# Another order of TensorE's blocks within a chunk of linear attention

## The edit

The mixing moves in front of the chunk's first projection, so that it follows the sums at once. The carried part moves to right behind the next scores; the chunk's last projections and the turned weights follow it. The other engines' programs and the order in which the two shared banks are used stay as they are.

```diff
                 kv_sums(c)
+                mix(c)
                 project1(i + 1, f[0:1])
-                mix(c)
                 chunk_vk(c + 1)
                 project1(i + 1, f[1:3])
                 scores1(c + 1)
+                if c < NCH - 1:
+                    carry(c)
                 project1(i + 1, f[3:])
                 if ch == 0 and i:
                     turn_weighted(i - 1)
                 if c == NCH - 2:
                     turn_weighted(i)
-                if c < NCH - 1:
-                    carry(c)
                 for n in OUTS_OF[c]:
                     chunk_out(n)
```

## What the kernel has to compute

```python
def step(kv, inp):                      # one chunk of 128 tokens, all 16 heads, D = 64
    qi, ki, vi = inp
    scores = einsum('bhtd,bhsd->bhts', qi, ki) * mask
    o = einsum('bhts,bhsd->bhtd', scores, vi) + einsum('bhtd,bhde->bhte', qi * q_dec, kv)
    kv = blk_dec * kv + einsum('bhtd,bhte->bhde', ki * k_dec, vi)
    return kv, o
q = rope(x @ Wq.T); k = rope(x @ Wk.T); v = x @ Wv.T     # 16 heads of q, 4 of k and v
out = lightning_attention(q, k, v) @ Wo.T
x = x + out + expert_mixture(x)
```

## Where the time went without the edit

| what | before |
|---|---|
| median of 3 runs | 464.24 us (461.84 to 467.5) |
| the profiled execution's own time | 464.19 us |
| span of its profile | 462.5 us |
| TensorE busy | 408.5 us (88%) |
| VectorE busy | 341.8 us (74%) |
| ScalarE busy | 271.3 us (59%) |
| GpSimd busy | 212.2 us (46%) |
| mean granted clock of TensorE | 0.974 |
| chain that ended last, by engine | PE 51%, DVE 15%, ACT 12%, POOL 9%, issue 6%, DMA 5% |

### Its profile

One profiled execution on the slowest core, in us unless ns is written; L12 is line 12 of the kernel. 1 busy time (PEld: TensorE's weight loads), 2 busy tenths in 40 slices (PEclk: granted clock), 3 DMA queues, 4 the chain that ended last, 5 costly groups with the idle time before them and its releaser, 6 DMA issues.

```text
span 462.5 us, 11824 instructions
## 1 busy us (share of the span) xinstructions
PE 408.5 (88%) x4719; PEld 202.8 (44%) x4720; DVE 341.8 (74%) x591; ACT 271.3 (59%) x611; POOL 212.2 (46%) x315
## 2 busy tenths in 40 slices
PE   2798879899898889999988997998898999899996
PEld 1254323324242332424323234543654765477875
DVE  5867879887888898888873576598776766676641
ACT  2657467887988688887875652446742333336330
POOL 3004343616242345874212129459966736596220
PEclk9999599999999999999998798999999999999999
DMA  8563052341703020030000023022121202210000
GB/s 261 159 197 78 1 191 85 132 116 25 246 2 79 1 77 5 2 79 1 2 2 2 1 92 136 1 92 93 47 93 60 80 26 93 81 59 27 4 24 26
DMA packets 19355, 32.11 MB, mean 69 GB/s; under 512 B 2704, under 2 KB 7376, under 8 KB 18980
## 3 DMA queue, kind: packets, MB, share of 16 engines
q1 hardware_dynamic: 19300, 31.35, 21.1%
HBM read 13.32 MB, written 8.06 MB: 46 GB/s over the span
## 4 chain that ended last, share of the span: by engine, by line
PE 51%; DVE 15%; ACT 12%; POOL 9%; issue 6%; DMA 5%; SPq 3%; ACTq 0%; DVEq 0%; POOLq 0%
PE PS L765 10%; ACT prob L1575 9%; DVE pmax L1222 8%; PE PS L747 7%; PE PS L996 5%; POOL qr L1720 3%; PE PS L620 3%; DMA turned<-by_sin 2%; PE PS L969 2%; SPq L510 2%; PE PS L956 2%; DMA q_op<-mrow 2%; PE PS L883 2%; PE PS L687 2%; PE PS L635 2%
## 5 line engine op out<-in xcount | busy, mean ns | idle before, releaser
L1222 DVE TENSOR_REDUCE pmax<-PS 128x8 f32<-128x1024 f32 x144 | 171.1, 1221 | 35.0 <-PE PS L635 26.4
L1575 ACT ACTIVATE prob<-PS 128x512 f32<-128x512 f32 (+1 forms) x320 | 156.5, 563 | 51.4 <-PE PS L747 50.1
L747 PE MATMUL PS<-q_op,k_op 55*128 55x512 bf16 (+3 forms) x384 | 95.3, 338 | 11.9 <-ACT prob L1575 6.1
L1735 POOL TENSOR_SCALAR_AFFINE_SELECT prob<-prob 128x512 f32<-128x512 f32 x64 | 39.9, 635 | 132.0 <-ACT prob L1575 131.8
L620 PE MATMUL PS<-k_op,q_op 52*128 52x512 bf16 (+3 forms) x384 | 85.7, 336 | 9.0 <-DVE pmax L1222 7.0
L765 PE MATMUL PS<-prob,vaug 128*16 128x512 f32 (+3 forms) x768 | 79.8, 503 | 1.7 <-POOL prob L1735 1.5
L747 PEld LDWEIGHTS PS<-q_op,k_op 55*128 55x128 bf16 x384 | 26.3, 95 | 95.9 <-ACT prob L1575 77.2
L1781 POOL TENSOR_TENSOR xn<-state,c_sb 128x512 f32<-128x512 f32 x28 | 29.1, 1040 | 36.5 <-DVE state L1415 27.1
L1720 POOL TENSOR_TENSOR qr<-qr,turned 128x512 f32<-128x512 f32 x32 | 42.9, 1359 | 6.1 <-DMA turned<-by_sin 6.1
L1595 ACT COPY vk<-PS 128x512 f32<-128x512 f32 x16 | 9.4, 585 | 49.7 <-PE PS L894 49.7
L883 PE MATMUL PS<-xnT,w_sb 128*128 128x512 f32 x60 | 31.8, 627 | 4.0 <-DVE by_sin L1249 4.0
(11 more groups left out here) (196 smaller groups left out, 611.9 us busy)
## 6 DMA issues: line engine op xcount, KB each, us to landing
turned<-by_sin SPq DMA_DIRECT2D x80, 128.0 KB, 2.1
k_op<-k_scr SPq DMA_DIRECT2D x14, 220.0 KB
q_op<-q_scr SPq DMA_DIRECT2D x14, 208.0 KB
c_sb<-const_dram SPq DMA_DIRECT2D x1, 2060.0 KB, 7.7
w_sb<-w_dram SPq DMA_DIRECT2D x1, 1876.0 KB, 8.0
q_scr<-part_a SPq DMA_DIRECT2D x6, 256.0 KB, 3.3
k_scr<-part_a SPq DMA_DIRECT2D x6, 256.0 KB, 3.8
q_scr<-part_b SPq DMA_DIRECT2D x6, 256.0 KB, 3.4
```

Source lines behind the costliest of these rows:

```text
L747: last = mm(PS[:, ST_AT[s, h] % ST_BANKS, at:at + nn], k_op[rows, slot, h // 2, P * j:P * j + P], q_op[rows, slot, h // 2, P * i0:P * i0 + ...
L1222: vec.tensor_reduce(pmax[:, of_pair, at:at + TPS], both.rearrange("p a (b c) -> p a b c", c=P), AX.X, ALU.max).then_inc(done, 1)
L1575: sca.activation(prob[:, s % P_SLOTS, h, 0:UNIT_W[u]], PS[:, k % ST_BANKS, 0:UNIT_W[u]], ACT.Exp).then_inc(s_read, 1)
L1735: po.affine_select(out=blk, in_=blk, compare_op=ALU.is_ge, fill=0.0, base=0, pattern=[[0, GH], [1, P]], channel_multiplier=-1).then_inc(s_ ...
```

## A guess before measuring

Layer 1: TensorE busy nearly all the time, paced partly by VectorE's drains of two PSUM banks. +0.9 - 0.9 + 0.4 for each of two later spans, some 0.7 more: about +1.3 us, 465.5 us, range 461.5 to 469.5.

## On the chip

Run time stayed within half a per cent, up by 0.45%.

| what | before | after |
|---|---|---|
| median of 20 runs each | 464.19 us | 465.77 us |
| ratio, 95% interval | 1 | 1.0045 [1.0026, 1.0065] |
| the profiled execution's own time, span | 464.19, 462.5 us | 465.82, 464.1 us |
| TensorE busy | 408.5 us | 402.8 us |
| VectorE busy | 341.8 us | 343.8 us |

A forecast was written before the change was run, and what follows sets the result against it.

The forecast's parts named there:

- Fewer changes between quarter and full products: TensorE in layer 1: some 17 merged pairs, two changes of about 0.1 us each, would give 3 to 4 us.
- the later first projection delays VectorE's chain by 0.9 us: First chunk of a span: the projection starts behind the mixing, its drain heads the waits, the chunk ends about 0.9 us later.
- Where the mixing meets a late ScalarE copy: Later spans: some 0.7 us more where the mixing meets a late copy of the chunk before.
- The second chunk gives about 0.9 us back: Second chunk of a later span: about 0.9 us returned; the carried part, about 1 us, falls into TensorE's 1.73 us stall.
- A stall of about 0.6 us: Next projection into the same bank waits for a 1.3 us drain; stall about 0.6 us, third chunk loses about 0.4.
- slow case: 0.6 us stall in all nine projecting chunks, GpSimd's chain 0.9 us later in three spans, nothing given back: 472 us.
- Nothing in the first and last spans: No change in the first span, where GpSimd sets the pace, nor the last, where ScalarE's copy holds the output.

The follow-up runs named there:

- the shorter drain: Against the kernel after: the sine product of the first projection in a span's third chunk takes 64 of 512 columns; 465.65 us in a single execution.

## Review

### Why the prediction was right within its range, and where its terms were too small

It forecast 465.5 us with a range of 461.5 to 469.5; 465.77 was measured. The main cause of the outcome: the mixing's move costs more than the carried part's move returns. With the mixing moved alone the kernel took 469.40 us against 464.01 (ratio 1.0115 [1.0054, 1.0176]); with the carried part moved alone 462.97 (0.9974 [0.9942, 1.0005]); with both 1.0045. In the stretch of seven chunks from the first chunk of the second span to the third chunk of the third (chunks 4 to 10, 78.63 us before) the mixing's move alone added 4.34 us, the carried part's move alone took away 1.02, and both together added 2.56. Most of the cost sits in the first chunk of each of these spans: with both moves but the mixing put back in the first chunks, the stretch took 78.22 us and the kernel 463.48.

- **Fewer changes between quarter and full products give 3 to 4 us to TensorE.** The saving is real: a sums block held TensorE 0.91 or 0.92 us ahead of the mixing and 1.02 or 1.03 ahead of a projection. "TensorEngine Tiling (Array Packing)" of the Trainium skill, under "Key Properties", says that a change of tiling mode drains the array; the trace fits this, with about 0.11 us for this change, though no run parts a drain from the other costs of the change. It was smaller than forecast: in the seven chunks, which hold ten of the seventeen merged pairs, TensorE's busy time fell by 1.50 us, about 0.15 a pair where 0.2 was assumed. And its idle time rose there by 4.06. Engine time was saved where other engines set the pace.
- **In a span's first chunk, the later first projection delays VectorE's chain by 0.9 us.** The mechanism held: with the mixing put back in those chunks alone, they went from 14.75 and 13.83 us to 12.68 and 12.67, the lengths before. The size was too small. In the third span the chunk grew by 1.16 us: 0.86 from the later start of the drain (3.05 us into the chunk instead of 2.19), and 0.29 because a short VectorE subtraction behind it, 0.19 us before, now fell into a GpSimd product and took 0.48. The forecast had no term for that.
- **Where the mixing meets a late ScalarE copy, 0.7 us more.** In the second span's first chunk the mixing waited 0.68 us for that copy, and the chunk is 0.92 us longer than its twin in the third span (14.75 - 13.83).
- **The second chunk gives about 0.9 us back.** Measured 0.98 and 0.97, though second chunks with the same order of blocks differed by up to 0.36 us between two profiles. The carried part now runs while VectorE drains; TensorE's 1.73 us wait for the bank in the third span became 0.23.
- **A stall of about 0.6 us opens ahead of the next projection into the same bank, and costs the third chunk 0.4 us.** It opened in all nine projecting chunks, and measured 0.73 us; the third chunk lost 0.65 and 0.63. In the third span that projection starts 0.53 us later into the third chunk (4.39 us instead of 3.86), which is the stall less the 0.20 saved ahead of it, as assumed; the scores then start another 0.11 us later behind it. Cutting the drain in front of the stall by 0.47 us cut the stall by 0.46. The second chunks became shorter in spite of the stall, so there it did not set the chunk's length. Nine such stalls did not add up to the 472 us that the prediction gave as its slow case, and the second chunks did give time back, which that case had ruled out.
- **Nothing in the first and last spans.** +0.17 us and +0.06 us in the two profiles. In the last span the carried part's earlier end was lost to a longer wait for ScalarE's copy of the turned weights (0.16 to 0.35 us).

The step that failed is thus the size of the sum. Its terms, two spans of +0.9 - 0.9 + 0.4 and 0.7 once, make 1.5 and were written as 1.3; the two profiles show 2.56 us in those seven chunks. The terms that were mis-sized are the first chunk (0.9, measured 1.16), the third (0.4, measured 0.64) and the late copy (0.7, measured 0.92). That the forecast time came within 0.3 us of the measured one is therefore in part luck: the loss in layer 1 was about twice the one forecast, and while the medians differ by 1.6 us, executions at the same mean granted clock (0.981 or 0.982) differ by 3.5 (462.95 us before, 466.42 after).

What stays open: the first span, where GpSimd sets the pace (it was busy in all of its fourth chunk, 7.30 us), took between 35.95 and 38.41 us in the six kernels. The three longest each contain chunks at a lower granted clock: 38.41 with the mixing alone and 37.50 with the shorter drain have a fourth chunk at 0.82 and 0.83 (9.36 and 9.17 us), 37.05 with the carried part alone a second at 0.89. At a granted clock of 1.00 it took 35.95, 36.12 and 36.76 us, and these 0.8 us were not followed. Whether an order of blocks brings on the lower clock is not shown.

### What to carry to other kernels

Before like blocks are put together, look at what the block moved apart was hiding: here the mixing gave VectorE time to drain a bank between two projections into it, and with it gone the drain became a stall of 0.73 us, more than six times the 0.11 us that merging saved at the end of a sums block. An order that saves time on the busiest engine should keep early the one instruction whose result heads another engine's chain; the two halves of such a change are worth timing apart, since here, over the same seven chunks, the mixing's move alone cost 4.34 us and the carried part's move alone gave 1.02 back.

### What the runs showed of the hardware

A VectorE subtraction of two SBUF operands, 128 x 32 (line 1358), takes 0.19 us; where it met GpSimd's product of values and decays it took 0.48 and ended 0.05 us behind it. VectorE and GpSimd, chunk 8 of the kernel after (the GpSimd row is two products in a row, from 382.11 to 383.29):

```profile
382.11 1.18 POOL L1764 TENSOR_TENSOR vdec<-vk,c_sb 128x256 f32<-128x256 f32 x2 [1.39 <-ACT vk L1595]
...
382.67 0.16 DVE L1356 MATCH_REPLACE8 apart<-apart 128x16 f32<-128x16 f32 x1
382.86 0.48 DVE L1358 TENSOR_TENSOR apart<-apart 128x32 f32<-128x32 f32 x1
383.38 0.29 DVE L1359 TENSOR_TENSOR w_sb<-apart 128x128 f32<-128x128 f32 x1
```

And the kernel before, where it ended ahead of GpSimd's:

```profile
381.24 0.19 DVE L1358 TENSOR_TENSOR apart<-apart 128x32 f32<-128x32 f32 x1
...
381.72 1.18 POOL L1764 TENSOR_TENSOR vdec<-vk,c_sb 128x256 f32<-128x256 f32 x2 [1.75 <-ACT vk L1595]
```

It was 0.48 or 0.49 us in all profiles where the two overlap (the whole change, the mixing alone, the shorter drain) and 0.19 in all where they do not (before, the carried part alone, the first chunk put back). The match-and-replace operations, which lie inside the same GpSimd product, kept their 0.16 us. "SBUF — State Buffer" of the Trainium skill, under "Who interferes with whom", says that a VectorE instruction with two SBUF inputs contends with a GpSimd instruction that reads SBUF; the trace agrees, with 0.29 us for this one. The subtraction of the same shape at the head of the gating, in chunk 7, behaved alike: it took 0.89, 0.85 and 0.91 us (the whole change, the mixing alone, the first chunk put back), each time ending 0.05 us behind a GpSimd product of 128 x 512, and 0.19 to 0.24 in the three other profiles, where it met only the start or the end of one. No run took a GpSimd product away alone, so this rests on the profiles side by side.
